# A two-layer graph kernel: matmuls on ones at the start, a reordered first step, and degrees stored in 8 byte pieces

**Profiler page.** The page is one execution under the profiler, slowest core; times in us unless marked ns, Lnnn a source line. Parts: engine busy times, 40 slices in busy tenths (PEclk is TensorE's granted clock), DMA queues, the critical chain, the costliest instruction groups (busy, mean ns, idle before and its releaser), DMA issues.

```text
span 433.2 us, 10081 instructions
## 1 busy us (share of the span) xinstructions
PE 417.7 (96%) x2995; PEld 386.2 (89%) x2995; DVE 380.0 (88%) x1228; ACT 289.2 (67%) x689; POOL 229.9 (53%) x334
## 2 busy tenths in 40 slices
PE   6899999999999999999999999999999999999992
PEld 3789999899999999999999999999989999999991
DVE  3587888999999999999999999999989999999885
ACT  3665676666776766676767667776756777676572
POOL 1265565466565445656544556555456655544541
PEclk9999999999999999999999999999999999999998
DMA  6535254564365563455677554354855456311102
GB/s 183 156 25 61 32 70 59 82 79 84 68 59 68 81 82 73 83 71 63 64 73 83 85 76 72 70 59 67 81 78 80 77 69 55 55 38 38 38 25 74
DMA packets 47902, 30.70 MB, mean 71 GB/s; under 512 B 10749, under 2 KB 47370, under 8 KB 47882
## 3 DMA queue, kind: packets, MB, share of 16 engines
q1 hardware_dynamic: 46794, 29.28, 46.8%
q10 hardware_dynamic: 1088, 1.18, 0.9%
HBM read 22.03 MB, written 8.42 MB: 70 GB/s over the span
## 4 chain that ended last, share of the span: by engine, by line
PE 83%; DVE 6%; DMA 5%; issue 3%; POOL 1%; ACT 1%; another core or an unknown queue 0%; POOLq 0%; DVEq 0%; ACTq 0%
PE bank L968 40%; PE bank L1065 20%; PE bank L980 6%; PE bank L1043 5%; PE bank L1001 3%; PE bank L940 3%; DMA dn_rows<-dn 2%; PE bank L1079 2%; DMA dn_wide<-dn_rows 2%; PE bank L958 2%; DMA adj_sb<-in_adj_dram 1%; PE bank L884 1%; PE bank L961 1%; PE bank L893 1%; DVE stats L674 1%
## 5 line engine op out<-in xcount | busy, mean ns | idle before, releaser
L394 POOL TENSOR_TENSOR rstd<-veps,minus_half 128x2 f32<-128x2 f32 x64 | 46.8, 731 | 113.8 <-DVE veps L683 113.8
L482 ACT ACTIVATE h<-bank,vec_cols 128x256 f32<-128x256 f32 x128 | 53.7, 470 | 47.6 <-PE bank L968 47.6
L304 POOL TENSOR_TENSOR h_sq<-h_sq 128x256 f32<-128x256 f32 x62 | 45.8, 760 | 47.2 <-ACT h_sq L490 32.1
L1065 PE MATMUL bank<-w2c_high,h_high 128*128 128x258 f32 x256 | 68.4, 293 | 0.2 <-ACT h_high L486 0.2
L1065 PE MATMUL bank<-w2c_low,h_high 128*128 128x258 f32 x256 | 65.3, 282 | 0.0
L688 DVE TENSOR_TENSOR h_low<-h,h_high 128x512 fp32r<-128x512 f32 x64 | 44.4, 693 | 13.9 <-ACT h_high L486 11.0
L968 PE MATMUL bank<-u_t_high,w1t_low 128*128 128x256 f32 x256 | 51.6, 283 | 0.0
L968 PE MATMUL bank<-u_t_low,w1t_high 128*128 128x256 f32 x256 | 51.5, 283 | 0.0
L968 PE MATMUL bank<-u_t_high,w1t_high 128*128 128x256 f32 x256 | 51.4, 282 | 0.0
L1065 PEld LDWEIGHTS bank<-w2c_high,h_high 128*128 128x128 f32 x256 | 48.7, 190 | 0.5 <-DVE q_sb L699 0.4
L1065 PEld LDWEIGHTS bank<-w2c_low,h_high 128*128 128x128 f32 x256 | 48.5, 190 | 0.1
(11 more groups left out here) (116 smaller groups left out, 1117.2 us busy)
## 6 DMA issues: line engine op xcount, KB each, us to landing
x_sb<-in_x_dram SPq DMA_DIRECT2D x32, 256.0 KB
out_dram<-out_sb SPq DMA_DIRECT2D x32, 256.0 KB
adj_sb<-in_adj_dram SPq DMA_DIRECT2D x30, 128.0 KB
hub_sb<-in_adj_dram SPq DMA_DIRECT2D x30, 128.0 KB
dn_wide<-dn_rows SPq DMA_DIRECT2D x30, 128.0 KB, 4.2
w_raw<-in_L_gnn_W_dram ACTq DMA_DIRECT2D x2, 512.0 KB, 3.8
w_raw<-in_L_gnn_W_dram SPq DMA_DIRECT2D x1, 512.0 KB, 4.3
dn_rows<-dn SPq DMA_DIRECT2D x30, 1.0 KB
```

What stands on the lines that cost most here:

```text
L304: ops.tensor_tensor(h_sq2[:, b], h_sq[:, 2 * b], h_sq[:, 2 * b + 1], ALU.add).then_inc(s_h_sq2, 1)
L394: nc.gpsimd.tensor_tensor(rstd, veps[:, :], minus_half[:, :], ALU.pow).then_inc(s_rstd, 1)
L482: nc.scalar.activation(h[:, m], z_banks(i, c)[b][:, (m % 2) * 2 * P:(m % 2 + 1) * 2 * P], ACT.Relu, bias=b1_col[:, m:m + 1]).then_inc(s_h, 1)
L1065: last = mm(ps_q[g][:, 0:D + 2], h_split[part][:, m, g, :], w2c[other][:, m, :], start=((part, m, other) == (HIGH, 0, HIGH)), stop=((part, ...
```

**Timings so far.**

| | before |
|---|---|
| time, median of 3 runs | 436.19 us (435.29 to 438.52) |
| profiled execution, its own time | 435.03 us |
| its span | 433.2 us |
| TensorE matmuls busy | 417.7 us (96%) |
| VectorE busy | 380.0 us (88%) |
| ScalarE busy | 289.2 us (67%) |
| GpSimd busy | 229.9 us (53%) |
| TensorE on the chain that ended last | 83% |
| degrees stored to DRAM | 30 times 1.0 KB |
| degree rows loaded back | 30 times 128.0 KB, median 4.2 us to landing |

**Task.**

```python
# layer 0
deg = adj.sum(-1, keepdims=True)
agg = (adj @ x) / maximum(deg, 1e-6)
x = layernorm(x + relu(concat([x, agg], 2) @ W.T))

# layer 1, H = (adj != 0), w = first row of adj of each graph
def hypergraph_conv(x, adj, W, b):
    Dn = 1 / (H @ w)          # 0 where the sum is 0
    Be = 1 / H.sum(axis=1)    # 0 where the sum is 0
    return Dn * (H @ (Be * (H.T @ (x @ W.T)))) + b
h = layernorm(relu(hypergraph_conv(x, adj, W1, b1))) * gamma + beta
x = layernorm(x + hypergraph_conv(h, adj, W2, b2) + x)
```

**Modification.** TensorE starts on six matmuls of ones as soon as the matrix of ones is there, into a bank that is not read. In the first step the spreading of the vectors, of the first degree row and of b2 stands behind the matmuls `neighbours(0, 0)` (the product p) and the masking of the sums (`mask_hub`) is a function of its own, called for pair 0 behind the low parts of the weights. GpSimd widens gamma and beta ahead of its first inverse root. The degrees lie in DRAM as 128 pairs of numbers, so that a partition's two numbers are one piece of 8 bytes; `dn_wide` has the same order and is read with a stride. The store of the degrees is issued ahead of the output's.

```diff
@@ -84,7 +84,7 @@
         safe = sb("safe", [P, 4])
         recips = sb("recips", [P, 4])
         dn = sb("dn", [P, 2, 2])
-        dn_wide = sb("dn_wide", [P, 2, 2, P])
+        dn_wide = sb("dn_wide", [P, 2, P, 2])
         dn_diag = sb("dn_diag", [P, 2, P])
         edges = sb("edges", [P, 2, 2, P], bf16)
         adj_n = sb("adj_n", [P, 2, P])
@@ -127,13 +127,14 @@
         out_sb = sb("out_sb", [P, 2, 2, D])
 
 
-        dn_rows = nc.dram_tensor("dn_rows", [2, 2, P], fp32, kind="Internal").ap()
+        dn_rows = nc.dram_tensor("dn_rows", [2, P, 2], fp32, kind="Internal").ap()
 
         bank = [ctx.enter_context(nc.psum_tensor(f"bank{i}", [P, 512], fp32)) for i in range(8)]
         ps_adj_t = bank[0][:, 0:2 * P]
-        ps_dn = bank[0][:, 2 * P:4 * P]
+        ps_dn = [bank[5][:, 0:2 * P], bank[0][:, 2 * P:4 * P]]
+        ps_vec, ps_b2 = bank[1][:, 3 * P:3 * P + 3 * KH], bank[5][:, D:2 * D]
+        ps_warm = bank[7][:, 0:P]
         ps_hub = [bank[4][:, 0:2 * P], bank[6][:, 0:2 * P]]
-        ps_b2, ps_vec = bank[5][:, 0:D], bank[5][:, D:D + 3 * KH]
         ps_w2_sum, ps_beta = bank[2][:, 0:D], bank[5][:, D:2 * D]
         ps_edges_t = bank[1][:, 0:2 * (P + 2)].rearrange("p (g e) -> p g e", g=2)
         ps_g = bank[5][:, 0:2 * P]
@@ -179,6 +180,7 @@
         s_edges = sem("edges_ready")
         s_picked = sem("picked_ready")
         s_dn_diag = sem("dn_diag_ready")
+        s_dn_ps = sem("first_dn_rows_spread")
         s_dn_first = sem("first_dn_wide_ready")
         s_dn_row = [sem(f"dn_row_written{i}") for i in range(2)]
         s_dn_wide = [sem(f"dn_wide_in{i}") for i in range(2)]
@@ -236,7 +238,7 @@
         s_shift2 = sem("shift2_ready")
         s_out = sem("out_ready")
 
-        CONSTS = 10
+        ONES, CONSTS = 3, 10
         FIRST = 2
         HIGH, LOW = 0, 1
         PASSES = ((HIGH, HIGH), (HIGH, LOW), (LOW, HIGH))
@@ -326,14 +328,13 @@
 
                 slot = c % 2
                 sp.wait_ge(s_dn, nth(i, c))
-                with nc.allow_non_contiguous_dma(reason="128 numbers of each graph"):
-                    sp.dma_start(dn_rows[slot].rearrange("g p -> p g"), dn[:, slot]).then_inc(s_dn_row[slot], 16)
+                sp.dma_start(dn_rows[slot], dn[:, slot]).then_inc(s_dn_row[slot], 16)
 
             def spread_dn(i, c):
 
                 slot = c % 2
                 sp.wait_ge(s_dn_row[slot], loads(i, c - 2))
-                row = dn_rows[slot:slot + 1].to_broadcast([P, 2, P])
+                row = dn_rows[slot:slot + 1].to_broadcast([P, P, 2])
                 sp.dma_start(dn_wide[:, slot], row).then_inc(s_dn_wide[slot], 16)
 
             def load_x(i, c):
@@ -363,11 +364,11 @@
                     load_adj(i, c + 4)
                 if live(i, c + 1) and later(i, c + 1, FIRST):
                     spread_dn(i, c + 1)
+                if live(i, c + 2):
+                    store_dn(i, c + 2)
                 if live(i, c - 3):
                     sp.wait_ge(s_out, nth(i, c - 3, 2, 1))
                     sp.dma_start(out_d[UNROLL * i + (c - 3)], out_sb[:, (c - 3) % 2]).then_inc(s_stored[(c - 3) % 2], 16)
-                if live(i, c + 2):
-                    store_dn(i, c + 2)
             run(sp, step)
             for slot in range(2):
                 sp.wait_ge(s_stored[slot], 16 * (PAIRS // 2))
@@ -426,14 +427,15 @@
                     inverse_root(i, c - 3, rstd2[:, (c - 3) % 2], veps2, s_veps2, s_rstd2)
                 if live(i, c + 2) and later(i, c, 1):
                     pick(i, c + 2)
+                if is_step(i, c, 0):
+                    pool.wait_ge(s_vec, 1)
+                    widen(gamma_wide, gamma_col)
+                    widen(beta_wide, beta_col)
                 if live(i, c):
                     inverse_root(i, c, rstd1[:, :], veps1, s_veps1, s_rstd1)
                 if is_step(i, c, 0):
                     pick(0, 1)
                     pick(0, 2)
-                    pool.wait_ge(s_vec, 1)
-                    widen(gamma_wide, gamma_col)
-                    widen(beta_wide, beta_col)
                 if live(i, c - 1) and not is_last(i, c - 1):
                     sum_squares(nc.gpsimd, pool, i, c - 1)
                 if live(i, c):
@@ -456,9 +458,8 @@
                     act.wait_ge(s_adj_lo, nth(i, c - 1))
                 nc.scalar.activation(adj_t[:, :], ps_adj_t, ACT.Copy).then_inc(s_adj_t, 1)
                 nc.scalar.activation(adj_t_split[HIGH][:, c % 2], ps_adj_t, ACT.Copy).then_inc(s_adj_hi, 1)
-                if not later(i, c, FIRST):
-                    nc.scalar.activation(dn_wide[:, c].rearrange("p g e -> p (g e)"), ps_dn, ACT.Copy)\
-                        .then_inc(s_dn_first, 1)
+                if is_step(i, c, 1):
+                    copy_dn(1)
 
             def scale_adj(i, c):
 
@@ -518,6 +519,12 @@
                 act.wait_ge(s_y_ps, nth(i, c, 2, g))
                 nc.scalar.activation(yb[HIGH][:, g], ps_y[g][:, D:2 * D], ACT.Copy).then_inc(s_yb_hi, 1)
 
+            def copy_dn(c):
+
+                act.wait_ge(s_dn_ps, c + 1)
+                nc.scalar.activation(dn_wide[:, c].rearrange("p e g -> p g e"),
+                                     ps_dn[c].rearrange("p (g e) -> p g e", g=2), ACT.Copy).then_inc(s_dn_first, 1)
+
             def copy_hub(c):
 
                 act.wait_ge(s_hub_ps, c + 1)
@@ -525,9 +532,10 @@
 
             def copy_vectors():
 
-                act.wait_ge(s_b2_ps, 1)
                 act.wait_ge(s_vec_ps, 1)
                 nc.scalar.activation(vec_cols[:, :], ps_vec, ACT.Copy).then_inc(s_vec, 1)
+                act.wait_ge(s_b2_ps, 1)
+                copy_dn(0)
                 nc.scalar.activation(b2_half[:, :], ps_b2, ACT.Copy, scale=0.5).then_inc(s_b2_half, 1)
 
             def first_copies():
@@ -636,6 +644,9 @@
                 if later(i, c, 1):
                     dve.wait_ge(s_adj_n, nth(i, c - 1, 2, 1))
                 nc.vector.reciprocal(recips[:, :], safe[:, :]).then_inc(s_recips, 1)
+
+            def mask_hub(i, c):
+
                 dve.wait_ge(s_recips, nth(i, c))
                 if later(i, c, 2 + FIRST):
                     dve.wait_ge(s_dn_row[c % 2], loads(i, c - 4))
@@ -644,7 +655,7 @@
                 if not later(i, c, FIRST):
                     dve.wait_ge(s_dn, nth(i, c))
                     if c > 0:
-                        dve.wait_ge(s_adj_ps, nth(i, c - 1))
+                        dve.wait_ge(s_dn_ps, c)
                     nc.vector.tensor_tensor(dn_diag[:, :], ident[:, :].unsqueeze(1).to_broadcast([P, 2, P]),
                                             dn[:, c % 2].unsqueeze(2).to_broadcast([P, 2, P]), ALU.mult)\
                         .then_inc(s_dn_diag, 1)
@@ -658,8 +669,8 @@
                     dve.wait_ge(s_dn_first, c + 1)
                 if later(i, c, 4):
                     dve.wait_ge(s_f_ps, nth(i, c - 4, 2, 1))
-                nc.vector.tensor_tensor(g_sb[:, c % 4], ps_g.rearrange("p (g e) -> p g e", g=2), dn_wide[:, c % 2],
-                                        ALU.mult).then_inc(s_g, 1)
+                nc.vector.tensor_tensor(g_sb[:, c % 4], ps_g.rearrange("p (g e) -> p g e", g=2),
+                                        dn_wide[:, c % 2].rearrange("p e g -> p g e"), ALU.mult).then_inc(s_g, 1)
 
             def invert_counts(i, c):
                 dve.wait_ge(s_adj_ps, nth(i, c))
@@ -748,11 +759,13 @@
                 mark_edges(0, 2)
                 sum_adj(0, 1)
                 invert_sums(0, 1)
+                mask_hub(0, 1)
                 sum_adj(0, 2)
                 low_parts(1, w1t, ps_z)
                 invert_counts(0, 1)
                 centre_w2()
                 invert_sums(0, 2)
+                mask_hub(0, 2)
                 low_u(0, 0)
 
             def step(i, c):
@@ -826,6 +839,7 @@
                                             ALU.add).then_inc(s_sq_sum, 1)
                 if live(i, c + 2):
                     invert_sums(i, c + 2)
+                    mask_hub(i, c + 2)
                 if live(i, c - 1):
                     dve.wait_ge(s_mean_sq, nth(i, c - 1, 2, 1))
                     dve.wait_ge(s_sq_sum, nth(i, c - 1))
@@ -844,12 +858,12 @@
             sum_adj(0, 0)
             invert_sums(0, 0)
             low_parts(0, wab, ps_z)
+            mask_hub(0, 0)
             run(dve, step)
 
         @block.tensor
         def _(pe):
             mm = nc.tensor.matmul
-            pe.wait_ge(s_consts, CONSTS)
 
             def turn_weights(n, jobs):
 
@@ -894,6 +908,19 @@
                                   stop=(n == 2 and k == KD - 1))
                 last.then_inc(s_y_ps, 1)
 
+            def warm_up():
+
+                pe.wait_ge(s_consts, ONES)
+                for n in range(6):
+                    mm(ps_warm, ones_sq[:, :], ones_sq[:, :], start=True, stop=True)
+                pe.wait_ge(s_consts, CONSTS)
+
+            def spread_dn(c):
+
+                pe.wait_ge(s_dn_diag, c + 1)
```

(19 more changed lines are left out.)

**Predicted.** Steps were taken to last as long as TensorE's matmuls, which the change leaves alone; 2.6 us from the start plus 0.4 us from the store gave 3.0 us, so 433.1 us, range 431.2 to 435.2.

**Effect.** The kernel now needs 1.3% less time.

| | before | after |
|---|---|---|
| time, median of 4 runs each | 436.24 us (435.29 to 438.52) | 430.81 us (430.08 to 431.15) |
| profiled execution, its own time / span | 435.03 / 433.2 us | 430.08 / 428.3 us |
| VectorE busy, in the span | 380.0 us | 380.0 us |
| store of the degrees, its issue to the issue of the load behind it, median from 90 us on | 9.1 us | 4.6 us |

The ratio is 0.987, with a 95% interval of 0.983 to 0.990: 5.4 us faster, where 3.1 us were forecast, and 0.4 us under the lower end of the range. In the sets of runs of the kernel before that stand beside the experiments, three of 13 executions and one of 31 lie over 1.5% above the fastest; without these its medians are 440.6 instead of 441.79 us and 433.7 instead of 433.78 us.

The account below looks back on a forecast made before the run.

Parts of the forecast that it names:

- the steady steps: From 90 to 404 us: TensorE busy 313.86 of 314.00 us, so the store change can gain only before 90 us.
- the strided read of the degree row: VectorE's read of dn_wide: costs only if VectorE falls behind TensorE; strongest counter-case 0.15 us in each of 32 steps, 438 us.
- the start, 2.6 us: Before the steady stretch: 0.94 + 0.5 + 0.85 + 0.72 = 3.0 us gained, kept as 2.6 after some 0.4 for moved work.
- the half pace: TensorE at the start: matmuls on ones bring the fast pace, saving 0.94 us of weight transposes, up to 0.5 of first y.
- Moving the degree row and the widening: First step: degree row leaves the path before adjacency transposes, 0.85 us; gamma widened earlier removes 0.72 us before w2's sum.
- the small store: Later degree stores: 9.19 us to land, one 0.47 us VectorE wait; half the pieces, sent ahead of the output, gain 0.4 us.
- Place in the queue: Degree store issued ahead of the output: counted together with half as many pieces, 0.4 us gain for both.

**Why the prediction was too cautious.**

**The main cause.** The kernel became 5.4 us faster by two gains: storing the degrees in pieces of 8 bytes instead of 4, which the prediction had put at 0.4 us, and the new start, about 1.8 us. With the 8 byte pieces alone (old start, old place in the queue) the kernel took 432.28 us where the kernel before took 441.79 us on the same chip. With the new start alone and 4 byte pieces it took 440.55 us, no measurable difference; the interval of that ratio, 0.994 to 1.004, leaves room for a gain of 1.8 us. What the pieces are worth differs from one set of runs to the next, from 1.6 us (433.78 against 432.21 us) to these 9.5 us on two chips.

**Half right: the steady steps.** TensorE was busy for 313.86 us of the 314 from 90 to 404 us, and the prediction took from this that the store could gain only before 90 us. After the change it was 313.87 us. But with the new start and 4 byte pieces on another chip TensorE was busy for only 309.96 us there. The time that the pipeline's steps take beyond the steady 12.49 us each (the step excess) was 11.64 us in that execution, and 10.3 us of it lay in the steps that begin behind 90 us. Even between the two traces before and after the change 0.6 us of the gain lies behind 90 us, where the busy time shows nothing. Right without reserve: the strided read of the degree row costs VectorE nothing; the multiplication took a median of 418 ns before and 419 ns after.

**Too large: the start, 2.6 us.** On one chip, with 8 byte pieces in both (stored twice in the first), the old start took 432.21 us and the new one 430.46 us: 1.75 us. Without the matmuls on ones the changed kernel took 431.78 us, so by the medians they gave 1.3 us, close to the 1.4 us summed from the half pace (0.94 us of the transposes and 0.5 us of the first y). That this agrees is in part luck: in three of ten executions the changed kernel took 431.76 to 432.32 us, and the one of these that was profiled had the transposes at the slow pace. Moving the degree row and the widening had been given 0.85 and 0.72 us, less 0.4 us for the moved work; without the ones the reordered kernel was only 0.43 us faster than the old start, no more than the spread of these runs. Behind these waits stood others: in the chain after, the stretch from 16 to 22 us runs through ScalarE's copies of w2 and w1 and the scaling of w2.

**The step that failed: the small store, put at 0.4 us.** The sum took only the one wait that the trace named as the degree row's, 0.47 us on VectorE; the store's 9.19 us to landing, though on the chain that ended last, got no price of its own. The cost was elsewhere. While the 4 byte pieces are written, other traffic is held up: the same 15,628 packets of 512 bytes took 98 ns each on average before and 44 ns after, 22.0% and 10.0% of the 16 engines' time, while the small packets themselves took 2.5% and 0.9%. One instruction transfer that began between 66 and 68 us took 27.2% of the engines' time over those 2 us, 8.7 us in all (after the change, one of between 64 and 68 us took 0.9% over 4 us, 0.6 us). And at 74.6 us VectorE and ScalarE came out of waits of 0.84 and 1.08 us with no sender in the profile.

That instruction transfer ended some 2 us later than these waits, and another of 8.3 us at 94.9 us cost its step nothing, so it shows that traffic is held up and not what ended the waits. These stalls stood in the prediction's own trace, but its sum has no term for them. In the two traces the step excess fell from 4.25 to 1.74 us, 2.5 us of gain where 0.4 us was counted. With the new start and 4 byte pieces on another chip VectorE waited eight times for the degree row, 3.4 us, and four times without a visible sender, 5.3 us. That the stalls come from the pieces is shown: with 8 byte pieces the excess lies between 1.67 and 1.77 us in six profiled executions of five kernels, with the old and the new start. (With 128 pieces of 4 bytes it was 1.72 us too, so it does not tell size from number.) By what path they reach a signal between two engines is not shown.

**Size, not number, for the transfers; open for the time.** With 256 pieces of 8 bytes per pair the stores landed after a median of 4.5 us and the data queue took 27.4% of the engines' time; with 128 pieces of 4 bytes (the second graph's degrees left out) it was 8.3 us and 42.6%. Times could not tell the two apart (432.21 and 432.59 us), for on that chip the whole 256 pieces of 4 bytes cost only 1.6 us (433.78 us). That smaller pieces also lie closer together in DRAM is a rival to their size that no kernel tested. The Trainium skill, "DMA: Bandwidth & Descriptors" (Specifications), says that transfers below 512 bytes are read, modified and written; both sizes lie below, and it makes no difference between them, while the runs here show a large one. The rule of the same page of the Trainium skill (Rules for kernel authors) that a strided last dimension becomes one descriptor per element agrees with the count here: the changed layout took away 3,840 packets, 30 stores of 128.

**Place in the queue: of no worth, and a risk.** Issuing the store ahead of the output was counted with the 0.4 us of gain. With 8 byte pieces it made no difference (432.49 and 432.28 us); with 4 byte pieces it made the kernel 26 us slower (467.98 us), and VectorE waited six times, 17.6 us in all, for a degree row that came late; the steps' excess there was 36.6 us, so these waits need not be all of it.

**The range.** Its lower end, 431.2 us, lay 1.9 us under the forecast, while the store's term alone was 2.1 us too small by the two traces (2.5 us against 0.4 us). What the store costs the kernel before is not one number: its median was 433.8, 436.2 and 441.8 us in three sets of runs, the highest and the lowest on two different chips, while four kernels with 8 byte pieces and the old or partly new start kept within 431.8 to 432.5 us.

**What to carry to other kernels.**

Lay out a small side store so that a partition's numbers form one contiguous piece; if all that is at hand is 4 byte pieces, do not issue them ahead of large transfers. Look at how long a tiny store takes to land and at how long the other packets take beside it, not only at who waits for it: its cost can appear as waits between engines that have no visible cause. When a kernel's time spreads by 2% from run to run, find the transfer behind the spread before pricing a change by one trace.

**What the runs showed of the hardware.**

- Waits between compute engines without a sender in the profile go with the 256 pieces of 4 bytes. Counting stretches with a wait of over 0.4 us of this kind from 30 us on, the kernel before had one, the new start with 4 byte pieces four, and the 4 byte pieces ahead of the output seven; the six profiled executions with 8 byte pieces had none, and neither had the one with 128 pieces of 4 bytes, which ran on the chip where the store cost least.
- What ends such a wait is not shown. With the new start and 4 byte pieces, VectorE and ScalarE waited 1.99 and 3.17 us for products of TensorE that its records show as done, and went on at 254.0 us, when a store issued at 241.75 us landed (its load was issued at 254.13 us). Of the three other stretches in that execution, those that ended at 317.73 and 371.38 us also ended within 0.5 us of a landing, and the one that ended at 163.47 us 1.5 us after it. But with the 4 byte pieces ahead of the output all seven ended 1.1 to 3.0 us away from a landing of the store. No instruction transfer lay in the four stretches of the first execution, so instruction loading is not the explanation there.
- Matmuls on ones do not always bring the fast pace. TensorE's granted clock reads 1.00, the level of 2.4 GHz, in all windows of the first 16 us, and does not show the pace; the durations do. In one execution of the changed kernel the eight transposes behind the ones took 1.10 us, in another 1.97 us, behind ones that ran at the same times. In the first TensorE had been idle 0.47 us ahead of the adjacency row's matmuls, in the second 0.71 us. The Trainium skill, "TensorE: Matmul & The Clock Gate" (What's actually happening), says that how many matmuls stay slow varies from run to run of one kernel; these two executions agree.
